# Head stacks copied from SBUF to SBUF, rows of maxima by transfer, norms in groups of four tiles, and the causal mask on GpSimd

## The chip, the cores and the metric

The kernel runs on all 8 cores of one Trainium2 chip as one launch. The metric is the device time of an execution in microseconds (us), that of the slowest core. Every core holds the whole sequence of one of the two batches for the later stages, and writes two of its eight token tiles (128 tokens each) at the end. A measurement is compared with this kernel on the same chip.

## The reference, cut to what matters

Six blocks follow one another, each on a normalised input: a mixture of experts (half weight), a causal attention with a product memory, the same mixture again, a layer with full attention and experts, a windowed attention, and that layer a second time. There are 2 batches of 1024 tokens with 128 columns, and 16 heads of 8 columns.

```python
def _layernorm(x, axis=-1, eps=1e-05):
    return (x - m) / jnp.sqrt(v + eps)
...
    # _L0_attn_ref: causal
    scores = jnp.einsum('bhtd,bhsd->bhts', q, k) * scale
    scores = jnp.where(upper[None, None], -jnp.inf, scores)
    attn = jax.nn.softmax(scores, axis=-1)
...
    # _L1_ffn_ref: full attention, then experts; it norms its input again
    xn = _ln(x, ln1_g, ln1_b)
    scores = jnp.einsum('bqhd,bkhd->bhqk', q, k) / jnp.sqrt(jnp.float32(dh))
...
x = x + 0.5 * _L0_ffn_ref(_layernorm(x), ...)
x = x + _L0_attn_ref(_layernorm(x), ...)
x = x + 0.5 * _L0_ffn_ref(_layernorm(x), ...)
x = x + 0.5 * _L1_ffn_ref(_layernorm(x), ...)
x = x + _L1_attn_ref(_layernorm(x), ...)
x = x + 0.5 * _L1_ffn_ref(_layernorm(x), ...)
```

## The kernel before, in words

**Stages.** PLAN (L534) lists them: experts on all 16 tiles (2 batches), causal attention on both batches (16 jobs), experts on the core's own 8 tiles, the full layer (attention of 8 jobs, then experts), the windowed attention (8 jobs), and the layer once more for the core's two tiles ("quarter", 8 jobs), where the norm still covers ten tiles (eight of keys, two of its own). The engines run one program each and meet at semaphores. Each program walks the same list of events, which schedule() (L179) writes out.

**A job** is a pair of heads. Each has a stack of 48 rows in QS and KS (64 partitions apart): q and k are split into three bf16 parts whose product pairs (six groups of 8 rows) give scores of nearly f32 precision. Three more rows hold the maxima, so that the score product comes out with the maximum already taken off. For a job TensorE makes "max" units, products of queries by keys (max_part, L1055), from which VectorE takes row maxima into negmax (L1756). GpSimd splits these into three bf16 parts ("split", L800 to L803, into negparts). TensorE transposes negparts tile by tile ("rows", L1190, 8 transposes of 128x128 in a causal job), and ScalarE copies two pieces of 3x1024 from the bank into rows 32 to 34 of each head's stack in QS (L1437). Then come the "scores" chunks, keys by queries (score_part, L1090). In the causal stage each diagonal block of a chunk then gets a mask added by products of constants (mask_pair, L1052, "later_query"). ScalarE takes exponentials of two heads at once (L1425, 128x1024) into one of four PT buffers, three of which are the memory of Qp (so they print as Qp). TensorE multiplies them by V (L1125, "values"), two chunks behind the scores. After a job's last chunk ScalarE takes the sums (L1431) and TensorE gathers them (L1134).

A causal job has 9 chunks and 12 max units, a full one 16 and 16, a window one 2 and 4, a quarter one 4 and 4. In the window stage the events between the last scores of job 2 and the next rows read: scores(2,1), values(1,1), take(1), max(4, unit 1), rows(3). In the other stages the rows of job j+1 come ahead of the last scores of job j.

**Stacks.** The projections leave the parts in Qp and Kp, columns of a head on 8 partitions. stacks (L642) is on SP's queue: when a batch's Q parts are ready, and again when its K parts are, it issues six stores to q_stack_dram and k_stack_dram, one per product group. It waits until all have landed, and loads three jobs ahead, four loads of 51 rows per job (Q and K of two heads, L652). Once the last scores of a job are made, the load of the job three later follows. fix_rows (L630) writes constant rows at the kernel's start.

**Norms.** layer_norm (L1520, VectorE) does all tiles at once: statistics (L1526), their aggregate, an add of eps (L1532), a square root on ScalarE (L1294), a reciprocal, and a scaling per tile (L1539) that signals after every four tiles. The two layers with full attention norm twice in a row, X to LX and LX to XN. LX is also what the output is added to (add_out_bias on GpSimd, L744).

## Time and profile before

| | us |
|---|---|
| median of 3 runs (lowest to highest) | 1490.2 (1478.25 to 1492.39) |
| the profiled execution | 1492.57 |
| its span on the slowest core (others from 1481.9) | 1490.7 |

| stage, us of the span | PE busy | DVE | ACT | POOL |
|---|---|---|---|---|
| causal jobs, 350 to 620 | 236.9 | 203.9 | 172.7 | 28.5 |
| full jobs, 862 to 1040 | 155.1 | 134.1 | 140.7 | 8.8 |

The stages end, in the profiled execution, at about 253 (first experts), 644 (causal attention), 799 (second experts), 1062 (full attention), 1190 (its experts), 1316 (window), 1435 (quarter attention) and 1490. PE is TensorE, DVE VectorE, ACT ScalarE, POOL GpSimd, SP the engine whose queue carries the transfers. In a timeline each row is a run of equal instructions: start, busy us, engine, line, operation, tiles with shapes, count, and in brackets the idle time before and what ended it. The chain of waits follows the work back from the end of the span, always to what released it.

### The profile page before, as it was taken

The numbers are of one execution on the slowest core, as the hardware profiler recorded it, in microseconds if no ns is written. First come the engines' busy times: TensorE is split into PE (matmuls) and PEld (weight loads), VectorE is DVE, ScalarE is ACT, GpSimd is POOL, SyncE is SP. The second block draws the span as 40 slices with busy tenths as digits, with TensorE's granted clock in tenths as the row PEclk, the third lists the DMA queues.
The fourth block names the chain that finished last, engine by engine and source line by source line (L and its number), as shares of the span: only waits on it lengthen the run. The fifth ranks groups of instructions, "written<-read, shape, count | busy, mean of one in ns | idle before, by whom it ended". The sixth has DMA issues, their size and how long they took to land.

```text
span 1490.7 us, 26782 instructions; the slowest of 8 cores (1481.9 to 1490.7 us)
## 1 busy us (share of the span) xinstructions
PE 1168.6 (78%) x11319; PEld 798.9 (54%) x11319; DVE 757.2 (51%) x1580; ACT 694.4 (47%) x901; POOL 123.9 (8%) x285
## 2 busy tenths in 40 slices
PE   3899997807888888959996388888799946753767
PEld 3799997403444444557995022222599824441347
DVE  5222223678777777553224588784422244354543
ACT  2444443604666666724332077788444314422553
POOL 3000000382200000000000000000000001100100
PEclk9999999857999999968886589999799969856779
DMA  5000000320000000010100300010011031002013
GB/s 125 8 29 15 29 19 1 112 98 13 25 24 25 25 24 25 2 36 15 43 22 0 123 12 13 24 41 1 8 32 41 22 110 49 25 5 82 31 36 96
DMA packets 47722, 54.69 MB, mean 37 GB/s; under 512 B 4721, under 2 KB 28418, under 8 KB 47602
## 3 DMA queue, kind: packets, MB, share of 16 engines
q1 hardware_dynamic: 47602, 52.97, 11.2%
q8 instruction: 90, 1.47, 0.4%
q14 instruction: 30, 0.25, 0.1%
HBM read 37.38 MB, written 15.58 MB: 36 GB/s over the span
## 4 chain that ended last, share of the span: by engine, by line
PE 57%; DVE 20%; DMA 7%; ACT 6%; issue 5%; POOL 2%; SPq 2%; ACTq 0%; DVEq 0%
PE pO L943 17%; PE banks L930 13%; DVE negmax L1756 11%; PE pO L1125 6%; DMA KS<-k_stack_dram 5%; PE banks L1090 3%; PE banks L1068 3%; PE pO L846 2%; PE pO L1139 2%; ACT QS L1437 2%; ACT Qp L1425 2%; PE banks L1190 1%; PE banks L1052 1%; DVE W L1773 1%; PE banks L989 1%
## 5 line engine op out<-in xcount | busy, mean ns | idle before, releaser
L1756 DVE TENSOR_REDUCE negmax<-banks 128x2 f32<-128x1024 f32 (+4 forms) x384 | 398.8, 1065 | 192.5 <-PE banks L1068 102.4
L1346 ACT ACTIVATE hidden<-banks,bias 128x512 f32<-128x512 f32 (+1 forms) x300 | 191.5, 662 | 263.9 <-PE banks L930 260.5
L1425 ACT ACTIVATE Qp<-banks 128x1024 f32<-128x1024 f32 x240 | 244.7, 1025 | 123.7 <-PE banks L1052 81.0
L943 PEld LDWEIGHTS pO<-W,hidden 128*128 128x128 f32 x2256 | 274.9, 200 | 5.5 <-issue 0.6
L943 PE MATMUL pO<-W,hidden 128*128 128x128 f32 x2256 | 275.9, 283 | 0.4 <-issue 0.4
L1637 DVE SCALAR_TENSOR_TENSOR X<-pO,coef,X 128x128 f32<-128x128 f32 x282 | 79.8, 344 | 344.0 <-PE pO L943 344.0
L1068 PE MATMUL banks<-KS,QS 64*128 64x512 bf16 x704 | 136.4, 395 | 126.8 <-DVE negmax L1756 52.4
L930 PE MATMUL banks<-XS,W1S 128*128 128x512 f32 (+1 forms) x900 | 223.8, 400 | 11.2 <-DVE W1S L1665 8.6
L930 PEld LDWEIGHTS banks<-XS,W1S 128*128 128x128 f32 x900 | 166.8, 200 | 41.3 <-issue 7.0
L1068 PEld LDWEIGHTS banks<-KS,QS 64*128 64x128 bf16 x704 | 34.7, 95 | 235.8 <-issue 104.5
L1125 PE MATMUL pO<-Qp,VJ 128*32 128x256 f32 (+1 forms) x2208 | 159.2, 371 | 0.6 <-ACT Qp L1425 0.6
L1090 PE MATMUL banks<-QS,KS 64*128 64x512 bf16 (+3 forms) x768 | 123.7, 354 | 27.0 <-DVE negmax L1756 16.2
L1437 ACT ACTIVATE QS<-banks 3x1024 bf16<-3x1024 bf16 (+1 forms) x80 | 71.0, 887 | 132.7 <-PE banks L1190 131.7
L1425 ACT ACTIVATE PT<-banks 128x1024 f32<-128x1024 f32 x80 | 82.0, 1025 | 54.5 <-PE banks L1052 35.8
L1052 PE MATMUL banks<-halves 64*128 64x64 bf16 (+3 forms) x1216 | 94.4, 237 | 0.0
L1125 PEld LDWEIGHTS pO<-Qp,VJ 128*32 128x32 f32 x2208 | 52.6, 114 | 46.9 <-issue 19.6
L846 PE MATMUL pO<-const,XN 128*128 128x128 f32 x84 | 22.1, 433 | 68.8 <-DVE XN L1539 52.7
L1090 PEld LDWEIGHTS banks<-QS,KS 64*128 64x128 bf16 x768 | 34.0, 96 | 77.0 <-DVE negmax L1756 34.1
L1052 PEld LDWEIGHTS banks<-halves 64*128 64x128 bf16 x1216 | 58.7, 99 | 20.5 <-issue 2.5
L846 PEld LDWEIGHTS pO<-const,XN 128*128 128x128 f32 x84 | 14.9, 216 | 74.4 <-DVE XN L1539 41.6
L1125 PE MATMUL pO<-PT,VJ 128*32 128x256 f32 (+1 forms) x736 | 50.4, 352 | 0.4 <-ACT PT L1425 0.3
L800 POOL CAST negparts<-negmax 128x16 bf16<-128x16 f32 (+1 forms) x40 | 9.7, 242 | 346.0 <-DVE negmax L1760 346.0
(232 smaller groups left out, 973.6 us busy)
## 6 DMA issues: line engine op xcount, KB each, us to landing
W<-in_L_ffn_W_dram SPq DMA_DIRECT2D x64, 256.0 KB, 3.1
KS<-k_stack_dram SPq DMA_DIRECT2D x80, 108.4 KB
k_stack_dram<-Kp SPq DMA_DIRECT2D x30, 272.0 KB, 4.0
QS<-q_stack_dram SPq DMA_DIRECT2D x64, 102.0 KB
q_stack_dram<-Qp SPq DMA_DIRECT2D x24, 256.0 KB, 3.7
X<-in_L_attn_x_dram SPq DMA_DIRECT2D x4, 256.0 KB, 4.9
W<-in_L_ffn_rW_dram SPq DMA_DIRECT2D x4, 256.0 KB, 3.1
hidden<-in_mask_consts_dram SPq DMA_DIRECT2D x4, 128.0 KB
```

What stands on the lines that cost most here:

```text
L846: ins = pe.transpose(bank[:, q * P:(q + 1) * P], a, ident)
L930: ins = pe.matmul(pU[c][:, 0:w], W1S[k][wp][:, c * P:(c + 1) * P], XS[xp][:, blk, 0:w], start=(m == 0), stop=(m == 2))
L943: ins = pe.matmul(y[:, r * P:(r + 1) * P], hidden[u % 2][:, c, r * P:(r + 1) * P], W2[k][:, c, :], start=(c == 0), stop=(c == FC - 1))
L1052: ins = pe.matmul(o[m], selected(hh, m), mask, start=False, stop=(m == 1), skip_group_check=True)
L1068: ins = pe.matmul(o[:, 0:w], Q[:, t * P:(t + 1) * P], K[:, WIN + at:WIN + at + w], start=True, stop=not last, skip_group_check=True)
L1090: ins = pe.matmul(o[:, x:x + count * P], K[:, WIN + kt * P:WIN + (kt + 1) * P], Q[:, q * P:(q + count) * P], start=(x == 0), stop=not caus ...
L1125: ins = pe.matmul(o, w, tiles, start=(c == 0 and m == 0), stop=(c == mode.H - 1), skip_group_check=True)
L1346: act.activation(hidden[u % 2][:, c, 0:w], pU[c][:, 0:w], ACT.Gelu, bias=bias1[k][:, c:c + 1]).then_inc(gelu_done, 1)
L1425: act.activation(PT[at % PT_RING], pair.rearrange("p h f -> p (h f)"), ACT.Exp, scale=SCALE).then_inc(exp_done, 1)
L1437: ins = act.activation(QS[j % BUFFERS][at:at + PARTS, 0:mode.QW], rows[at:at + PARTS, 0:mode.QW], ACT.Copy)
L1637: ins = dve.scalar_tensor_tensor(X[:, t, :], pO[u % 2][:, r * P:(r + 1) * P], coef[:, e, t:t + 1], X[:, t, :], ALU.mult, ALU.add)
L1756: dve.tensor_reduce(dst, src, AX_X, ALU.max, negate=True).then_inc(a_free, 1)
```

## The change

Four parts:

1. **Stacks.** The two DRAM tensors, their stores, fix_rows and the waits on them are gone. load now copies from Qp and Kp straight into QS and KS, SBUF to SBUF: per head and tensor three transfers (group rows 0 to 23, 24 to 39, 40 to 47), so twelve per job, where a part that serves several groups is broadcast. The loads of the first two jobs are issued for Q as soon as Q's parts are ready, then for K. PT no longer shares Qp's memory: it is PT, a new PT_more, and two halves of XN.
2. **Rows of maxima.** negparts becomes 128x48, so TensorE makes one transpose and ScalarE one copy (48x128) into max_rows. SP then issues two transfers per job, which lay it out as three rows per head at rows 48 to 50 of QS. SP walks the schedule for this: a load follows the last scores of its job in the order of the events, rows stand where "rows" stands. The first scores of a job wait for these transfers (rows_in). The max units read 48 rows, the scores 51.
3. **Norms.** layer_norm goes quad by quad (four tiles): spreads of the next quad, then the scaling of the one before. Where two norms followed each other (twice), one pass makes both factors from the variance and scales X straight to XN. LX is made by GpSimd in add_out_bias.
4. **Causal mask.** The mask products of the causal scores are gone. After the exponentials of a chunk with a diagonal block (8 blocks per job), GpSimd runs affine_select over 128 x 2 x 128 of PT, which writes zeros where the key is later than the query, and the values of that chunk wait for it (diagonal_cleared).

```diff
+Q_GROUPS = [(0, 3), (0, 2), (0, 1)]
+K_GROUPS = [(0, 1), (1, 1), (2, 1)]
+GROUP_ROWS = [(0, 3), (3 * DH, 2), (5 * DH, 1)]
...
-        PT = [Qp[k][:, :, :].rearrange("p b t -> p (b t)").bitcast(F32) for k in range(PARTS)] + [PT_own[:, :]]
+        PT = [PT_own[:, :], PT_more[:, :], XN_all[:, 0:SEQ], XN_all[:, SEQ:2 * SEQ]]
...
             def stacks(mode):
+                def load(j, which):
+                    k, b = j % BUFFERS, 2 * j // HEADS
+                    parts, groups, dst, w = (Kp, K_GROUPS, KS, PADDED) if which else (Qp, Q_GROUPS, QS, mode.QW)
+                    src = 1 if mode.kind == "quarter" and not which else b
+                    for hh in range(2):
+                        at = (2 * j + hh) % HEADS * DH
+                        for (part, count), (row, copies) in zip(groups, GROUP_ROWS):
+                            into = dst[k][STACK * hh + row:STACK * hh + row + copies * DH, 0:w]
+                            held = parts[at:at + DH, part:part + count, src, 0:w]
+                            if count < copies:
+                                held = held.broadcast_to([DH, copies, w])
+                            sp.dma_start(into, held).then_inc(stack_in[k], 16)
...
-                        for grp in range(6):
-                            rows = HEAD_ROWS[grp]
-                            sp.dma_start(dst[b, :, rows.start:rows.stop, 0:w], parts[part_of[grp]][:, src, 0:w])\
-                              .then_inc(stack_stored, 16)
-                    sp.wait_ge(stack_stored, n.stored)
-                for j in range(BUFFERS, mode.jobs):
-                    sp.wait_ge(st_ready, n.g + mode.H * (j - BUFFERS + 1))
-                    load(j)
+                for which in range(2):
+                    sp.wait_ge(parts_ready, n.parts + which + 1)
+                    for j in range(2):
+                        load(j, which)
+                for which in range(2):
+                    load(2, which)
+                for what, j, x in mode.schedule():
+                    if what == "rows":
+                        sp.wait_ge(rows_ready, n.a + j + 1)
+                        rows = PARTS * mode.TQ
+                        for hh in range(2):
+                            at = STACK * hh + ROWS
+                            sp.dma_start(QS[j % BUFFERS][at:at + PARTS, 0:mode.QW].rearrange("m (t q) -> m t q", q=P),
+                                         max_rows[j % 2][rows * hh:rows * (hh + 1), :]).then_inc(rows_in[j % 2], 16)
+                    elif what == "scores" and x == mode.H - 1 and j + BUFFERS < mode.jobs:
+                        sp.wait_ge(st_ready, n.g + mode.H * (j + 1))
+                        for which in range(2):
+                            load(j + BUFFERS, which)
...
                 pool.wait_ge(xn_ready, n.xn)
+                if mode.kind in ("full", "quarter"):
+                    for t in mode.out_tiles:
+                        ins = pool.tensor_scalar(LX[:, t, :], X[:, t, :], mv[:, t, 0:1], rstd[:, t, 0:1], ALU.subtract, ALU.mult)
...
+                    elif what == "scores" and mode.diagonals[x]:
+                        pool.wait_ge(exp_done, n.g + at + 1)
+                        for col in mode.diagonals[x]:
+                            block = PT[at % PT_RING].rearrange("p (h f) -> p h f", h=2)[:, :, col:col + P]
+                            pool.affine_select(block, block, [[0, 2], [1, P]], ALU.is_ge, 0.0, 0, -1).then_inc(diagonal_cleared, 1)
...
-                for kt, q, count, x in mode.chunks[c]:
-                    if causal and q == kt:
-                        ins = mask_pair([[o[:, x:x + P // 2], o[:, x:x + P]] for _, _, o in heads], "later_query",
-                                        [slice(0, P // 2), slice(0, P)])
...
+                        if mode.diagonals[x]:
+                            pe.wait_ge(diagonal_cleared, mode.cleared[H] * j + mode.cleared[x + 1])
...
-                        for t in range(mode.TQ):
-                            ins = pe.transpose(rows[:, t * P:(t + 1) * P], negparts[:, t, :], identb)
+                        pe.transpose(pair[0:rows, 0].bitcast(BF16)[:, 0:P], negparts[:, 0:rows], identb).then_inc(rows_out, 1)
...
-                        for hh in range(2):
-                            at = STACK * hh + MAXROW
-                            ins = act.activation(QS[j % BUFFERS][at:at + PARTS, 0:mode.QW], rows[at:at + PARTS, 0:mode.QW], ACT.Copy)
+                        act.activation(max_rows[j % 2][0:rows, :], pair[0:rows, 0].bitcast(BF16)[:, 0:P], ACT.Copy).then_inc(rows_ready, 1)
...
+            def layer_norm(src, dst, tiles, twice=False):
+                def spreads(quad):
+                    for t in quad:
+                        ins = dve.bn_stats(stats[:, t, :], src[:, t, :])
...
+                    if twice:
+                        dve.tensor_scalar(held[:, :, 1], var, 1.0 + EPS, EPS * EPS, ALU.mult, ALU.add)
+                    dve.tensor_scalar(held[:, :, 0], var, EPS, None, ALU.add).then_inc(var_ready, 1)
+                def normed(quad):
+                    dve.wait_ge(std_ready, n.std)
+                    link(dve.reciprocal(tiles_of(rstd, quad)[:, :, 0:1 + twice], tiles_of(spread, quad)[:, :, 0:1 + twice]))
+                    for t in quad:
+                        ins = dve.tensor_scalar(dst[:, t, :], src[:, t, :], mv[:, t, 0:1], rstd[:, t, twice:twice + 1],
+                    ins.then_inc(xn_ready, 1)
+                for m, quad in enumerate(quads(tiles)):
+                    spreads(quad)
+                    if m:
+                        normed(quads(tiles)[m - 1])
+                normed(quads(tiles)[-1])
...
-                    layer_norm(X, LX, arg.normed, False)
-                    layer_norm(LX, XN, arg.normed)
+                    layer_norm(X, XN, arg.normed, True)
```

## Rows read from the trace of the kernel before

**Rows 1.** The page's part 4: the chain that ended last, by line

```profile
PE pO L943 17%; PE banks L930 13%; DVE negmax L1756 11%; PE pO L1125 6%; DMA KS<-k_stack_dram 5%; PE banks L1090 3%; PE banks L1068 3%; PE pO L846 2%; PE pO L1139 2%; ACT QS L1437 2%; ACT Qp L1425 2%; PE banks L1190 1%; PE banks L1052 1%; DVE W L1773 1%; PE banks L989 1%
```

**Rows 2.** Timeline, starts of full, window, quarter: start, us, queue or engine, idle before

```profile
823.40 4.96 SPq L664 DMA_DIRECT2D k_stack_dram<-Kp  x6
...
839.85 1.47 PE L1068 MATMUL banks<-KS,QS 64*128 64x512 bf16 x6 [18.32 <-DMA KS<-k_stack_dram]
...
1208.74 4.75 SPq L664 DMA_DIRECT2D k_stack_dram<-Kp  x6
...
1225.05 0.51 PE L1062 MATMUL banks<-KS,QS 64*128 64x192 bf16 x4 [12.59 <-DMA KS<-k_stack_dram]
...
1343.54 3.94 SPq L664 DMA_DIRECT2D k_stack_dram<-Kp  x6
...
1358.19 1.46 PE L1068 MATMUL banks<-KS,QS 64*128 64x512 bf16 x6 [15.67 <-DMA KS<-k_stack_dram]
```

**Rows 3.** Chain of the window stage: start, us, engine, tile, line

```profile
1236.26 0.34 PE banks L1062 x4
...
1274.80 0.50 PE banks L1062 x4
...
1291.69 1.04 PE pO L1134 x32
1292.73 0.58 PE pO L1108 x32
```

**Rows 4.** DMA view, 1190 to 1320 us in 40 slices

```profile
GB/s 0 0 0 0 27 305 331 328 21 76 76 77 76 84 3 59 79 0 46 79 12 60 81 5 57 78 0 48 82 13 0 5 0 0 5 0 5 0 0 0
```

**Rows 5.** Timeline, norms of the start and of the full stage

```profile
10.71 3.26 DVE L1532 TENSOR_SCALAR mv<-mv 128x16 f32<-128x16 f32 x1
...
799.83 1.65 DVE L1526 BATCH_NORM_STATS2 stats<-X 128x6 f32<-128x128 f32 x8
...
802.87 2.14 DVE L1539 TENSOR_SCALAR LX<-X,mv,rstd 128x128 f32<-128x128 f32 x8
```

**Rows 6.** Timeline, one issue on SP's queue

```profile
1238.02 0.30 SPq L652 DMA_DIRECT2D KS<-k_stack_dram  x1
```

**Rows 7.** DMA issues: count, size of each, median us from issue to landing

```profile
k_stack_dram<-Kp SPq DMA_DIRECT2D x30, 272.0 KB, 4.0
...
out_dram<-X SPq DMA_DIRECT2D x1, 128.0 KB, 1.8
```

**Rows 8.** Timeline, around the maxima's rows of one causal job

```profile
543.00 1.02 ACT L1425 ACTIVATE PT<-banks 128x1024 f32<-128x1024 f32 x1 [1.08 <-PE banks L1052]
...
545.59 0.27 POOL L803 TENSOR_TENSOR negparts<-negrest,negparts 128x16 bf16<-128x16 f32 x1
...
546.41 0.64 PE L1125 MATMUL pO<-PT,VJ 128*32 128x128 f32 x16
...
547.56 0.61 PE L1190 MATMUL banks<-masks,negparts 128*128 128x128 bf16 x8
...
548.20 2.04 ACT L1437 ACTIVATE QS<-banks 3x1024 bf16<-3x1024 bf16 x2 [0.66 <-PE banks L1190]
...
551.44 0.39 PE L1090 MATMUL banks<-QS,KS 64*128 64x512 bf16 x2 [0.61 <-ACT Qp L1425]
```

**Rows 9.** Chain of that causal job

```profile
551.83 0.09 PE banks L1052 x4
```

**Rows 10.** Groups of GpSimd's instructions by line and shape

```profile
L779 POOL COPY VJ<-VW 128x256 f32<-128x256 f32 x8 | 3.1, 397 | 51.7 <-PE pO L1134 36.5 <-DVEq L1725 15.3
...
L764 POOL TENSOR_TENSOR prod<-hidden 128x256 f32<-128x256 f32 x6 | 8.1, 1357 | 0.4
```

**Rows 11.** Timeline, around the maxima's rows of one full job

```profile
954.77 0.62 PE L1190 MATMUL banks<-masks,negparts 128*128 128x128 bf16 x8
...
959.33 0.39 PE L1090 MATMUL banks<-QS,KS 64*128 64x512 bf16 x2 [0.31 <-DVE negmax L1756]
```

More of the change, by code:

```diff
@@ L174, in __init__ @@
         self.H, self.U = len(self.chunks), len(self.units)
+        self.diagonals = [[x for kt, q, _, x in chunk if kt == q and kind == "causal"] for chunk in self.chunks]
+        self.cleared = [sum(len(a) for a in self.diagonals[:c]) for c in range(self.H + 1)]
         self.lead, self.rows_lead = {"causal": (0.45, 0.2), "full": (0.3, 0.15)}.get(kind, (0.8, 0.4))
@@ L229 @@
 class Count:
-    v = s = a = g = o = p = u = xn = xt = coef = coefT = picks = vp = aot = jobs = rows = xs = projections = first = 0
-    stored = parts = s_in = step = var = std = gate = gexp = bias1 = slot = 0
+    v = s = a = g = o = p = u = xn = xt = coef = coefT = picks = vp = aot = jobs = xs = projections = first = splits = 0
+    parts = s_in = step = var = std = gate = gexp = bias1 = slot = 0
     def __init__(self):
-        self.w, self.w2, self.loads = [0, 0], [0, 0], [0] * BUFFERS
+        self.w, self.w2, self.loads, self.rows = [0, 0], [0, 0], [0] * BUFFERS, [0, 0]
 def build(nc, d, out):
@@ L458, in build @@
         negparts_ready, rows_ready = sem("negparts_ready"), sem("rows_ready")
+        rows_in = [sem(f"rows_in_{k}") for k in range(2)]
         rows_out = sem("rows_out")
@@ L565, in parts_of @@
             off = (WIN if which else 0) + at
-            return [p[:, b, off:off + width] for p in (Kp if which else Qp)]
+            return [(Kp if which else Qp)[:, m, b, off:off + width] for m in range(PARTS)]
         def pair_products(engine, lines, dst, g):
@@ L676, in stacks @@
                 n.g += mode.H * mode.jobs
+                n.a += mode.jobs
                 for k in range(BUFFERS):
                     sp.wait_ge(stack_in[k], 16 * n.loads[k])
+                for k in range(2):
+                    sp.wait_ge(rows_in[k], 16 * n.rows[k])
             for kind, arg in PLAN:
@@ L791, in attention @@
                 tq = mode.TQ
-                for what, j, _ in mode.schedule():
+                for what, j, x in mode.schedule():
                     if what == "job" and mode is CAUSAL and j < NT // 4:
@@ L807, in attention @@
                         copy_v(mode, j + 2, j % 2)
-                n.rows += mode.jobs
+                n.splits += mode.jobs
                 n.o += mode.jobs
+                n.g += mode.H * mode.jobs
             for kind, arg in PLAN:
@@ L1086, in score_part @@
                     return mask_pair(outs, "window_queries", [slice(0, WQ)] * 2)
-                causal = mode.kind == "causal"
                 for kt, q, count, x in mode.chunks[c]:
@@ L1219, in attention @@
                 n.o += mode.jobs
-                n.rows += mode.jobs
+                n.splits += mode.jobs
                 n.jobs += mode.jobs
@@ L1292, in s_take, with norm_turn @@
                 return pO[k % 2][:, :]
-            def deviation(tiles):
-                n.var += 1
-                act.wait_ge(var_ready, n.var)
-                act.activation(tiles_of(std, tiles), tiles_of(mv, tiles)[:, :, 1], ACT.Sqrt).then_inc(std_ready, 1)
-            def norm_turn(tiles, gb=None):
-                deviation(tiles)
+            def norm_turn(tiles, gb=None, twice=False):
+                for quad in quads(tiles):
+                    n.var += 1
+                    act.wait_ge(var_ready, n.var)
+                    held = tiles_of(spread, quad)[:, :, 0:1 + twice]
+                    act.activation(held, held, ACT.Sqrt).then_inc(std_ready, 1)
                 for quad in quads(tiles):
@@ L1411, in attention @@
             def attention(mode):
-                act.wait_ge(stack_stored, n.stored)
                 H = mode.H
@@ L1431, in attention @@
                     elif what == "rows":
[L1432 to L1438 removed]
+                        rows = 2 * PARTS * mode.TQ
+                        act.wait_ge(rows_out, n.splits + j + 1)
+                        act.activation(max_rows[j % 2][0:rows, :], pair[0:rows, 0].bitcast(BF16)[:, 0:P], ACT.Copy).then_inc(rows_ready, 1)
                 n.g += H * mode.jobs
                 n.p += H * mode.jobs
[L1441 removed]
+                n.splits += mode.jobs
             def out_proj(mode):
```

134 lines of the change are left out of this document (43 added, 91 removed).

## The prediction

> **What bounds the kernel now.** First the chain that ended last, on the page [rows 1]. It is a chain of TensorE with two lines of the experts on top (L943, L930), which the change leaves alone. What the change touches is smaller: 5% of the span waits for the transfer KS<-k_stack_dram, 2% for ScalarE's L1437, a few per cent lie in the norms. The forecast therefore has to be made stage by stage, and five places matter: the norms, the starts of the attention stages, and the steady jobs of the causal, the full and the two short stages (window, quarter).
>
> Second, the timeline where the three later attentions begin [rows 2]. The last K part is written when its stores are issued: 823.40, 1208.74 and 1343.54. The first maxima run at 839.85, 1225.05 and 1358.19. So 16.4, 16.3 and 14.7 us pass in which TensorE waits, for six stores to DRAM, their landing, and the loads back. In the causal stage the memory products cover this, and I count no start there.
>
> Third, the chain in the window stage [rows 3]: four periods from the first maxima of one job to those of the next take 38.5 us, 9.6 each. The DMA row of the same stage [rows 4] reads about 330 GB/s while stacks are stored and 76 to 84 while they are loaded; one job's 400 KB at 76 are 5.3 us, plus issue and landing. This stage, and the quarter stage like it, waits for loads.
>
> **The norms.** In the full stage the first of two passes begins at 799.83 and has scaled its tiles at 805.01, 5.2 us: statistics 1.65, scaling 2.14, the other 1.4 small operations and a wait for ScalarE [rows 5]. The change drops one pass and cuts the other into two quads, so some of the small operations come twice, while the wait is covered by the other quad: -5.2 + 0.5 = -4.7. The quarter stage does ten tiles: a pass is 1.4 + 1.25 x 3.8 = 6.2, three quads cost 1.1, -5.1. A single norm has nothing removed: I take +1.1 for sixteen tiles, four quads (twice), +0.2 for eight (twice). At the kernel's start an add of 128x16 took 3.26 us [rows 5], most of that more than such an add can be inside the 1.4 above; GpSimd's memsets ran until then. The first quads now meet those memsets earlier, and the quads behind them have more left to do: +2.5, between 0 and +4. Sum -4.7. The LX tiles that move to GpSimd (eight operations, 2.5 us if each is near a copy) lie under the projection; without that cover they would cost those 2.5.
>
> The Trainium skill, SBUF — State Buffer, section Who interferes with whom, says that a VectorE operation in a two-port mode and a GpSimd operation shut each other out for the whole instruction. The 3.26 us agree; by it the start would lose about what I take.
>
> **The starts.** An issue on SP takes 0.30 us [rows 6], about 0.34 with the gap behind it. Q's blocks are projected before K's, so the twelve issues of two jobs' Q stacks (4.1 us) go out while K is made; if none did, each start would lose 4.1. The first job's K stacks are six issues, 2.1 us. For landing I have 1.8 us (128 KB) and 4.0 (272 KB) [rows 7]; the last piece carries 17 KB, so I take 2.1. The first maxima then stand 4.2 us behind K instead of 16.4 and 14.7: -12.2 in full, -10.5 in quarter. In window VectorE is busy with V some 5 us after K: -11.3. Sum -34.0; with 4.0 for landing -28, with Q late as well -16.
>
> **A job of the causal stage** [rows 8]. Eight transposes start at 547.56, two ScalarE copies of 1024 columns follow (2.04), then the exponentials behind them, and at 551.44 the next job's scores. After the change: one transpose (0.1), one copy of 128 columns (0.25, between an eighth of 1.02 and 1.02), SP's wake and two issues (0.7), landing 2.0 (1.8 to 4.0). That is 550.6, and TensorE's own work lasts until about then: -0.85 per job; with a landing of 4.0 it is +1.2. The mask of one chunk of scores stands with 0.09 us on the chain [rows 9]; eight are removed per job, some five in stretches where TensorE sets the pace: -0.5 (0 to -0.7).
>
> GpSimd's selection covers 128x256 numbers. The nearest rows are a copy of that size, 0.40, and a product of that size, 1.36 [rows 10]; I take 0.6, as it has one input. It is hidden if it ends before the values of its chunk. The exponentials at 543.00 end at 544.02 and their values start at 546.41, so 2.4 us are free [rows 8]. But GpSimd's order puts the split of the maxima ahead, which ends at 545.86: the selection behind it ends at 546.5 to 547.3. +0.2 (0 to +0.8). In all -1.15 per job, 15 jobs, -17.3. The bounds reach from -30 (both copies count in full) to +20.
>
> **A job of the full stage.** From the transposes at 954.77 to the next scores at 959.33 are 4.6 us [rows 11]. With one transpose, a small copy behind the exponentials that run, and the transfer, the rows land near 958.1; the maxima on VectorE would hold those scores until 957.9. -1.2 for seven jobs, -8.4; a landing of 4.0 makes it +0.7 each.
>
> **A job of the window stage** gets worse, by the order on SP's queue. The schedule puts the last scores of job j ahead of the rows of job j+1, and there SP loads job j+3: twelve issues now, 3.6 to 4.1 us, and the rows stand behind them although they are ready some 1.5 us after the scores. Then 0.6 for their issues, 2.0 to land, and on TensorE scores, gather, values, two maxima and scores again: gather and values are 1.6 [rows 3], the rest I put at 2.9. 10.8 against 9.6 for five jobs, some 0.4 for the last two: +6.5 (-4 to +15). In quarter the rows come ahead of the load, and twelve issues and a landing, 6 us, are about what four issues and a 5 us transfer were: -1 (-6 to +4).
>
> The Trainium skill, DMA: Bandwidth & Descriptors, section Why a DMA increments its semaphore by 16 and not by 1, lets a transfer use only as many engines as divide the outer sizes of both sides: three for 51 rows, eight for the new 8, 16 and 24. The 76 GB/s agree with three engines beside sixteen at 330. By it the new load would run near 200 GB/s, below its issue time, and the sum would stay.
>
> **The sum** is -4.7 - 34.0 - 17.3 - 8.4 + 6.5 - 1 = -58.9. The profiled execution took 1492.6 (span 1490.7 and 1.9 around it), 2.4 above the median of the runs shown. 1492.6 - 58.9 = 1433.7; I give 1434.
>
> **Rivals.**
> The rows land late. If the small transfers land in 4.0 us, every job waits 2 more: 31 in causal, 14 in full, 14 in window, 8 in quarter, 67 in all. 1501, within 1% of before. For it: the row of 4.0; against: that row carries 272 KB, these 6. 0.10.
>
> GpSimd becomes the bound: the slower side. A job of 17 us holds 8 selections and 1.9 us of splits and copies; from 1.9 us per selection on GpSimd sets the pace. At 2.5 the job takes 21.9 instead of 18, 16 jobs lose 62 and the gain of 17 is gone: 1434 + 62 + 17 = 1513; at 3.0 it is 1577. For it: no row shows this operation; against: both nearest rows lie below 1.4. 0.10.
>
> The direct stacks start no sooner, since transfers out of eight partitions are slow. At half of 76 GB/s the 610 KB ahead of the first maxima take 16 us, the starts give nothing, and each of ten window and quarter jobs waits some 4.5 more: 1434 + 34 + 45 = 1513. For it: no row has SBUF on both sides; against: stores out of SBUF reach 330 GB/s. 0.06.
>
> The short stages don't suffer and the causal stage gains its bound: 1434 - 8 - 13 = 1413. For it: an issue can take less than 0.30 with fewer rows; against: the order on SP is fixed. 0.15.
>
> **How the numbers follow.** The forecast with the spread of its terms has 0.59; its own range is 1418 to 1455. With the fast case (most of it above 1406) and the mild half of late rows, 1406 to 1474 holds eight in ten. A measurement of this kernel tells about 1%, 15 us, from no change. Faster by more: 0.59 + 0.15 and 0.03 of the late rows, 0.77. Within 1%: the rest of the late rows and 0.03 of the two slow cases, 0.10. Slower: 0.13.
>
> **What would show it.** First maxima some 4 us behind the last K part in full and quarter; in window twelve issues on SP ahead of two small ones, and TensorE waiting for those; selections of about 0.6 us and no long wait of the values for GpSimd; one short ScalarE copy where L1437 had two; one norm pass less in both l1 stages. A selection of 2 us, rows that land after 3 us, or a first load of over 6 us would make the forecast wrong.

## The result, and the profile after

The changed kernel takes 1551.9 us (median), the kernel before 1484.2 on the same chip: a ratio of 1.0447, 95% interval 1.0363 to 1.0532. Forecast were 1434, with 1406 to 1474 as the range. The profiled execution took 1549.06, its span is 1547.3, against 1490.7. Some executions of any of these kernels run some per cent slower, with the cores of one die at a lower clock than the other's; a ratio uses undisturbed executions alone, and where too few of those were left the tables below give none.

Stages, from the first statistics of one norm to those of the next (the first from the start of the span), in us, in the two profiled executions:

| stage | before | after | difference |
|---|---|---|---|
| first experts | 253.8 | 258.2 | +4.4 |
| causal attention | 398.7 | 407.9 | +9.1 |
| second experts | 147.3 | 131.7 | -15.5 |
| full attention | 258.7 | 240.0 | -18.7 |
| its experts | 132.1 | 132.2 | 0 |
| window attention | 130.5 | 178.7 | +48.2 |
| quarter attention | 116.9 | 147.1 | +30.2 |
| last experts | 52.8 | 51.5 | -1.3 |

The loss lies in the two short stages: they lose 78.4 us, more than the 56.6 by which the span grew. The second experts' 15.5 us are none of the change: TensorE's granted clock there was 0.81 on every core before (700 to 795 us) and 0.98 to 1.00 after (710 to 795). The profiled execution of e3 below, which has the same code there as the changed kernel, took 148.0, with 0.81 on cores 2 and 3 and 0.98 to 1.00 on the other six.

The chain that ended last, by line, on the page of after (what answers to [rows 1]). SP's own issues are on it with 9% (L637, stacks) and 2% (L657, rows of maxima), the landing of the rows with 4%; the wait for KS<-k_stack_dram and ScalarE's two copies are gone.

```profile
PE pO L945 16%; PE banks L932 12%; DVE negmax L1757 11%; SPq L637 9%; PE pO L1126 5%; DMA QS<-max_rows 4%; PE banks L1074 3%; PE banks L1095 3%; PE pO L1140 2%; SPq L657 2%; PE banks L1054 2%; DVE XN L1537 1%; DVE W L1774 1%; PE banks L991 1%; PE pO L848 1%
```

The starts of the full, window and quarter stages, timeline of after ([rows 2] before). The last K part was written at 817.7, 1188.3 and 1365.7. In the full stage SP was still issuing Q's twelve copies then (813.66 + 9.04), and K's began 5 us later; the other two starts look alike. The first maxima stand 11.3, 10.9 and 10.8 us behind K, against 16.5, 16.4 and 14.7 before (last K parts at 823.3, 1208.7 and 1343.5).

```profile
813.66 9.04 SPq L637 DMA_DIRECT2D QS<-Qp  x12
822.74 8.59 SPq L637 DMA_DIRECT2D KS<-Kp  x12
828.97 1.46 PE L1074 MATMUL banks<-KS,QS 48*128 48x512 bf16 x6 [14.86 <-DMA KS<-Kp]
...
1193.00 8.60 SPq L637 DMA_DIRECT2D KS<-Kp  x12
1199.22 0.50 PE L1068 MATMUL banks<-KS,QS 48*128 48x192 bf16 x4 [7.88 <-DMA KS<-Kp]
...
1370.34 8.53 SPq L637 DMA_DIRECT2D KS<-Kp  x12
1376.50 1.46 PE L1074 MATMUL banks<-KS,QS 48*128 48x512 bf16 x6 [12.17 <-DMA KS<-Kp]
```

The price of those issues, by source line of after: minimum, median and maximum in ns. It is 0.69 us, 0.72 with the gap behind it (8.60 for twelve); [rows 6] showed 0.30. It hardly depends on what is copied: the copies of 8 rows, which need no broadcast, are the minimum of 0.65, those of 24 rows take 0.70, and a copy of 4 KB costs what one of 17 KB does.

```profile
L637 SPq DMA_DIRECT2D QS<-Qp x240: 647/687/1372, 280.3 to 1463.6; - x120
L637 SPq DMA_DIRECT2D KS<-Kp x240: 647/684/1266, 289.5 to 1467.9; - x120
...
L657 SPq DMA_DIRECT2D QS<-max_rows x80: 694/736/795, 352.4 to 1483.4; - x80
```

One window job and one quarter job, timeline of after. In the window ScalarE has the rows ready at 1219.5, but SP issues the load until 1226.9, and the scores start at 1229.7; TensorE is idle for 9.8 us. Jobs are 17.9 to 19.3 us apart, the first and the last aside ([rows 3]: 9.6 before). In the quarter stage the rows go first, and TensorE waits 7.35 us for the load (5.8 to 6.0 in the jobs behind it): it lands 1.7 us after the twelfth issue. Jobs are 15.8 us apart (8.5 to 11.2 before).

```profile
1218.16 4.39 SPq L637 DMA_DIRECT2D QS<-Qp  x6
...
1219.27 0.27 ACT L1431 ACTIVATE max_rows<-banks 48x128 bf16<-48x128 bf16 x1
...
1222.59 4.28 SPq L637 DMA_DIRECT2D KS<-Kp  x6
1226.91 1.55 SPq L657 DMA_DIRECT2D QS<-max_rows  x2
...
1229.70 0.61 PE L1089 MATMUL banks<-QS,KS 51*128 51x64 bf16 x16 [9.79 <-DMA QS<-max_rows]
...
1396.68 4.39 SPq L637 DMA_DIRECT2D QS<-Qp  x6
...
1401.12 4.28 SPq L637 DMA_DIRECT2D KS<-Kp  x6
1407.09 0.61 PE L1074 MATMUL banks<-KS,QS 48*128 48x512 bf16 x2 [7.35 <-DMA KS<-Kp]
```

The DMA row of the window stage after (1190 to 1330 us in 40 slices, [rows 4] before) never passes 50 GB/s while stacks are loaded. A job's 396 KB over the 8.7 us of its issues are 46: the issues set this rate.

```profile
GB/s 49 46 48 49 47 49 15 0 28 44 45 6 0 28 47 42 6 0 21 44 50 9 5 0 40 46 33 5 0 28 46 43 6 0 5 4 0 5 4 0
```

Causal jobs, from rows to rows, table of windows (us; then busy us and counts of PE, PEld, DVE, ACT, POOL; granted clock, DMA share, GB/s): one of before, then three of after. At the upper clock a job takes 17.45 (18.16 before). Of after's fifteen periods six last some 19 us or more, at granted clocks of 0.91, 0.83 or, once, 0.70. Before had one such (20.3 at 0.92), and two of 18.7 and 18.9 at 1.00. On this core, the slowest, the long ones give back what the others gain: 275.6 from first to last rows, 273.5 before. Over the eight cores it is 268.8 to 275.6, with a median of 270.2; before it was 273.4 to 273.5 on all of them.

```profile
547.56:565.72 18.16, 15.97 (x229) 8.71 (x230) 13.68 (x21) 11.73 (x12) 1.29 (x5) 1.00 0.08 26
...
408.12:425.57 17.45, 15.17 (x189) 7.33 (x190) 13.69 (x22) 9.98 (x11) 7.29 (x20) 1.00 0.17 26
425.57:444.80 19.23, 16.61 (x189) 7.52 (x190) 15.68 (x28) 9.98 (x11) 4.23 (x14) 0.91 0.16 23
516.20:538.92 22.72, 20.86 (x189) 9.61 (x190) 13.79 (x22) 10.10 (x11) 4.28 (x14) 0.70 0.13 20
```

GpSimd's selection, a group of after ([rows 10] bounded it by 0.40 and 1.36): 0.41 us.

```profile
L804 POOL TENSOR_SCALAR_AFFINE_SELECT XN<-XN 128x256 f32<-128x256 f32 x64 | 25.8, 406 | 85.6 <-ACT XN L1421 85.6
```

### The profile page after: what moved, and what is told of

Read it like the earlier page. It is cut to its first block, busy times and chain, and to the rows that moved or that the text cites. A ratio compares the mean times of both kernels' runs of the same rounds, so it can differ in the third digit from the quotient of the medians.

```text
span 1547.3 us, 25865 instructions; the slowest of 8 cores (1533.3 to 1547.3 us)
## 1 busy us (share of the span) xinstructions
PE 1179.4 (76%) x10575; PEld 773.4 (50%) x10575; DVE 753.0 (49%) x1555; ACT 637.4 (41%) x873; POOL 174.9 (11%) x421
## 4 chain that ended last, share of the span: by engine, by line
PE 53%; DVE 21%; SPq 12%; DMA 6%; ACT 4%; issue 3%; POOL 2%; ACTq 0%; DVEq 0%
PE pO L945 16%; PE banks L932 12%; DVE negmax L1757 11%; SPq L637 9%; PE pO L1126 5%; DMA QS<-max_rows 4%; PE banks L1074 3%; PE banks L1095 3%; PE pO L1140 2%; SPq L657 2%; PE banks L1054 2%; DVE XN L1537 1%; DVE W L1774 1%; PE banks L991 1%; PE pO L848 1%
## 5 line engine op out<-in xcount | busy, mean ns | idle before, releaser
L945 PE MATMUL pO<-W,hidden 128*128 128x128 f32 x2256 | 263.7, 275 | 0.0
L1421 ACT ACTIVATE XN<-banks 128x1024 f32<-128x1024 f32 x160 | 163.8, 1028 | 178.4 <-PE banks L1095 121.6
L1074 PE MATMUL banks<-KS,QS 48*128 48x512 bf16 x704 | 142.6, 409 | 121.1 <-DMA KS<-Kp 59.5
L1095 PE MATMUL banks<-QS,KS 51*128 51x512 bf16 (+3 forms) x768 | 130.1, 373 | 49.0 <-DMA QS<-max_rows 34.9
L1074 PEld LDWEIGHTS banks<-KS,QS 48*128 48x128 bf16 x704 | 35.3, 96 | 235.8 <-issue 113.7
L1126 PE MATMUL pO<-XN,VJ 128*32 128x256 f32 (+1 forms) x1472 | 110.2, 382 | 1.7 <-POOL XN L804 1.3
L1421 ACT ACTIVATE PT_more<-banks 128x1024 f32<-128x1024 f32 x80 | 82.2, 1027 | 60.4 <-PE banks L1095 44.6
L1095 PEld LDWEIGHTS banks<-QS,KS 51*128 51x128 bf16 x768 | 34.7, 99 | 108.9 <-DMA QS<-max_rows 47.0
L1054 PE MATMUL banks<-halves 64*128 64x128 bf16 (+2 forms) x704 | 72.6, 291 | 0.0
L1126 PEld LDWEIGHTS pO<-XN,VJ 128*32 128x32 f32 x1472 | 36.3, 116 | 42.8 <-issue 29.6
L1126 PE MATMUL pO<-PT_more,VJ 128*32 128x256 f32 (+1 forms) x736 | 57.1, 394 | 0.0
L1431 ACT ACTIVATE max_rows<-banks 48x128 bf16<-48x128 bf16 (+1 forms) x40 | 10.7, 268 | 110.4 <-PE banks L1194 110.2
```

The source lines that it names most:

```text
L945: ins = pe.matmul(y[:, r * P:(r + 1) * P], hidden[u % 2][:, c, r * P:(r + 1) * P], W2[k][:, c, :], start=(c == 0), stop=(c == FC - 1))
L1054: ins = pe.matmul(o[m], selected(hh, m), mask, start=False, stop=(m == 1), skip_group_check=True)
L1074: ins = pe.matmul(o[:, 0:w], Q[:, t * P:(t + 1) * P], K[:, WIN + at:WIN + at + w], start=True, stop=not last, skip_group_check=True)
L1095: ins = pe.matmul(o[:, x:x + count * P], K[:, WIN + kt * P:WIN + (kt + 1) * P], Q[:, q * P:(q + count) * P], start=(x == 0), stop=True, sk ...
L1126: ins = pe.matmul(o, w, tiles, start=(c == 0 and m == 0), stop=(c == mode.H - 1), skip_group_check=True)
L1421: act.activation(PT[at % PT_RING], pair.rearrange("p h f -> p (h f)"), ACT.Exp, scale=SCALE).then_inc(exp_done, 1)
```

## The experiments

Theory A: the loss is the price of the stacks' issues on SP, in line with each short job. Rivals: the detour of the rows (B), GpSimd's selection (C). The kernels ran on several chips, each beside the kernel before on the same chip (its medians: 1490.5 for e1 to e4, 1507.8 for e5 to e8, 1525.3 for e9 and e10, 1492.0 for e11), so ratios are compared, and spans in us from the first rows of a stage to its last on the slowest core. For the causal stage the median of the eight cores stands beside it. Each kernel was profiled in one execution.

| kernel | ratio (95%) | causal | of eight | full | window | quarter |
|---|---|---|---|---|---|---|
| before | 1 | 273.5 | 273.5 | 165.4 | 65.1 | 61.7 |
| after | 1.0447 (1.0363 to 1.0532) | 275.6 | 270.2 | 159.5 | 117.7 | 98.9 |
| e1 stacks through DRAM | 0.9908 (0.9853 to 0.9963) | 280.3 | 271.2 | 158.8 | 74.3 | 57.2 |
| e2 ScalarE issues the rows | 1.0452 (1.0328 to 1.0576) | 306.6 | 304.9 | 163.7 | 86.0 | 87.1 |
| e3 rows ahead of the load | 1.0421 (1.0321 to 1.0521) | 269.2 | 271.7 | 159.8 | 110.2 | 97.4 |
| e4 mask on TensorE | 1.0374 (1.0273 to 1.0474) | 263.6 | 266.6 | 159.4 | 117.5 | 99.0 |
| e5 twelve loads from DRAM | one run | 268.8 | 269.6 | 159.4 | 97.3 | 79.5 |
| e6 mask on both | one run | 272.8 | 272.9 | 159.7 | 117.5 | 97.4 |
| e7 before, loads split | none | 278.9 | 275.3 | 165.0 | 61.5 | 51.0 |
| e8 e1 + e3 + e4 | none | 263.7 | 264.1 | 158.3 | 70.6 | 59.7 |
| e9 without the third copy | 1.0133 (1.0047 to 1.0219) | 271.1 | 272.5 | 159.9 | 97.3 | 82.7 |
| e10 e8, two queues | 0.9777 (0.9713 to 0.9841) | 264.3 | 266.5 | 158.7 | 67.6 | 57.3 |
| e11 no mask | two runs | 266.0 | 265.9 | 159.7 | 116.1 | 97.3 |

**e1, part 1 undone.** The twelve copies per job go, four loads of 48 rows and the stores to DRAM come back.

```diff
-                            sp.dma_start(into, held).then_inc(stack_in[k], 16)
...
+                            sp.dma_start(dst[k][STACK * hh:STACK * hh + ROWS, 0:w], src[2 * j + hh, :, 0:w])\
...
+                            sp.dma_start(dst[b, :, grp * DH:(grp + 1) * DH, 0:w], parts[:, part_of[grp], src, 0:w])\
...
```

> The changed kernel with part 1 undone: the stacks go through DRAM again (six stores per tensor and batch, four loads of 48 rows per job); the rows of maxima by transfer, the quads of the norms and the selection on GpSimd stay. Theory A (the loss is the price of the copies' issues on SP: twelve of 0.72 us and two of 0.77 for the rows, in line with each short job): the transposes of two window jobs stand again 9 to 10 us apart instead of 18, of two quarter jobs 9 to 10 instead of 16, and the time falls to 1455 to 1480, below the kernel before. Rival B (the detour of the rows by transfer costs the short stages, whatever the stacks do): a window and a quarter job stay 3 us or more above before, and the time is 1500 to 1530. Rival C (GpSimd's selection or the norms cost it): 1530 or more.

The two short stages lose 85 us of span (43.4 and 41.7), and the kernel is some 1% faster than before: A stands for the short stages, and C falls there. B keeps a part: window jobs are 10.3 to 13.3 us apart, not 9 to 10, and the rows still stand behind four issues. That the starts are hardly dearer through DRAM is the surprise: the first maxima stand 12.7, 12.9 and 11.1 us behind K, with direct copies 11.3, 10.9 and 10.8. Quarter jobs take 7.6 us, two of them 9.7, less than before. The DMA issues of e1 (count, KB each, us to landing) point to a reason, which e7 below takes up: a load has 48 rows now, and 102 KB land 2.5 us after their issue.

```profile
KS<-k_stack_dram SPq DMA_DIRECT2D x80, 102.0 KB, 2.5
...
QS<-q_stack_dram SPq DMA_DIRECT2D x64, 96.0 KB, 2.6
```

**e2 and e3, the order on SP.** e2 takes the rows' transfers off SP, e3 puts them first in the window stage.

```diff
 e2: in ScalarE's program, behind its copy into max_rows
+                        act.wait_ge(rows_ready, n.splits + j + 1)
...
+                            act.dma_start(QS[j % BUFFERS][to:to + PARTS, 0:mode.QW].rearrange("m (t q) -> m t q", q=P), ...)
 e3: in SP's program, window stage only
+                        if events[m + 1][0] == "rows":
+                            events[m], events[m + 1] = events[m + 1], events[m]
```

> The changed kernel, but ScalarE's own queue issues the two transfers of the rows of maxima, right after its copy; SP issues loads alone. Theory A with the order on SP: in the window stage the rows no longer stand behind twelve issues, and the period falls from 18.3 to 9 to 11 us (the issues of a load alone are 8.7); in the quarter stage, where the rows already stood ahead, it falls by the 1.5 of two issues, 15.8 to about 14.3; the time is 1480 to 1500. Rival B (landing of the rows is what is late, 1.9 us and more, whoever issues): both periods fall by under 2 us, and the time stays above 1530.

> The changed kernel, but in the window stage SP issues the rows of the next job ahead of the load that follows the last scores of the job; all else stays. Theory A with the order on SP: the period becomes what SP issues, 8.7 + 1.5 and some waiting, 10.5 to 12.5 instead of 18.3, so 1551.9 falls by 35 to 50, to 1500 to 1517; the quarter stage stays at 15.8. Rival B: the period stays above 16.

Both totals missed. In e2 quarter jobs took 14.2 us, as expected, and window jobs 12 to 14, above the 9 to 11 expected; but in the causal stage ScalarE's issues stand in front of the exponentials. In its timeline two of them end at 474.83, and the exponentials whose scores were done at 473.67 start 1.2 us late. The stage lost 31 us. Jobs at the upper clock were only 0.4 us longer (17.8); most of the loss is in jobs of 19.4 to 23.2 at granted clocks of 0.71 to 0.91. A row transfer's issue costs ScalarE as much as SP: median 0.73.

```profile
473.28 0.39 PE L1089 MATMUL banks<-QS,KS 51*128 51x512 bf16 x2
473.33 1.50 ACTq L1429 DMA_DIRECT2D QS<-max_rows  x2
...
474.93 1.02 ACT L1415 ACTIVATE PT_more<-banks 128x1024 f32<-128x1024 f32 x1 [1.63 <-PE pO L1120]
```

In e3 the window's jobs came down to 17.1 only, above the 16 that was to speak for B. But the wait is another: in its timeline TensorE waits for the load before it gets to the rows: max units of job j+2 precede the rows of job j+1 in its program, and their load is issued only after the scores of job j-1. So the load's issues are in the chain wherever the rows stand.

```profile
1252.72 4.28 SPq L637 DMA_DIRECT2D KS<-Kp  x6
...
1258.77 0.50 PE L1074 MATMUL banks<-KS,QS 48*128 48x192 bf16 x4 [4.05 <-DMA KS<-Kp]
...
1263.20 0.28 PE L1200 MATMUL banks<-masks,negparts 128*48 128x128 bf16 x1
...
1263.81 1.54 SPq L663 DMA_DIRECT2D QS<-max_rows  x2
```

**e9 and e5, the number of issues and their source.**

```diff
 e9
-                        for (part, count), (row, copies) in zip(groups, GROUP_ROWS):
+                        for (part, count), (row, copies) in zip(groups[:2], GROUP_ROWS[:2]):
 e5: e1's loads, cut
+                            for row, copies in GROUP_ROWS:
+                                sp.dma_start(dst[k][STACK * hh + row:STACK * hh + row + copies * DH, 0:w],
+                                             src[2 * j + hh, row:row + copies * DH, 0:w]).then_inc(stack_in[k], 16)
```

> The changed kernel without the third transfer of each head and tensor (the 8 rows 40 to 47): it leaves out the sixth product of parts, the smallest, and issues eight transfers per job in place of twelve; all else stays, and 5/6 of the bytes move. Theory A (the issues stand in line with a short job, 0.72 us each): window and quarter jobs are both 2.9 us shorter (18.3 to 15.4, 15.8 to 12.9), the starts about 3 us each, and the time falls by 40 to 55, to 1497 to 1512. Rival B (bytes or landings set the pace): the jobs fall by a sixth of 5 us or less, under 1 us, and the time by under 15.

> The kernel of e1 (stacks through DRAM), but each load of 48 rows is cut into three of 24, 16 and 8 rows, so that a job has twelve issues as in the changed kernel, with DRAM as their source. Theory A1 (an issue is dear because both ends are SBUF): the issues take about 0.3 to 0.4 us each, 4 to 5 us a job; quarter jobs stay under 9 us (7.6 in e1), window jobs go to 12 to 14 (rows behind them), and the time is 10 to 25 above e1. Theory A2 (any such issue costs 0.7 once there are many of them): quarter jobs near 14 us and window jobs near 17, 50 or more above e1.

e9 leaves out the sixth product of parts and with it the third copy of each head and tensor. It confirms A by its slope: four issues fewer, 2.9 us at 0.72 each, take 2.5 us off a quarter job (15.8 to 13.3), 2.8 off a window job (18.6 to 15.8 in the mean of the middle five), and 3% off the kernel, for a sixth of the bytes. In the quarter stage TensorE waits 3.51 us for the load where after had 5.8 to 7.4.

```profile
1424.28 2.87 SPq L637 DMA_DIRECT2D KS<-Kp  x4
...
1429.28 0.61 PE L1074 MATMUL banks<-KS,QS 48*128 48x512 bf16 x2 [3.51 <-DMA KS<-Kp]
```

In e5 twelve copies of the same rows out of DRAM cost 0.42 each, so the price belongs to the pair SBUF to SBUF more than to the count. The source's pattern alone is not the reason: the copies of 8 rows, which are plain on both sides, take 0.65 out of SBUF and 0.44 out of DRAM. A1's size was too hopeful all the same. Quarter jobs take 12.3 us on the slowest core, not under 9, and the two short stages 45 us more than in e1, where 10 to 25 was expected; twelve issues of 0.42 are still 5 us per job, and nothing here shows what makes up the rest.

```profile
L637 SPq DMA_DIRECT2D QS<-q_stack_dram x240: 301/417/1530, 306.2 to 1470.7; - x120
L637 SPq DMA_DIRECT2D KS<-k_stack_dram x240: 264/417/1711, 307.5 to 1472.1; - x120
```

**e7, the loads of the kernel before.** If 48 rows load so much faster, the stall that the change was to remove had another way out.

```diff
-                            sp.dma_start(dst[k][STACK * hh:STACK * hh + LOAD_ROWS, 0:w], src[2 * j + hh, :, 0:w])\
+                            sp.dma_start(dst[k][STACK * hh:STACK * hh + ROWS, 0:w], src[2 * j + hh, 0:ROWS, 0:w])\
...
+                            sp.dma_start(dst[k][STACK * hh + ROWS:STACK * hh + LOAD_ROWS, 0:w], src[2 * j + hh, ROWS:LOAD_ROWS, 0:w])\
...
```

> The kernel before with one edit: each load of 51 rows is two, of 48 and 3 rows, eight issues per job in place of four. Theory E (a load of 51 rows is slow by its count of rows: 76 to 84 GB/s before, where the loads of 48 rows in e1 land 102 KB in 2.5 us): window jobs fall from 9.1 to 8 to 9, quarter jobs from 9.3 to 7.5 to 8.7, the starts by 2 to 4 us each, in all 15 to 30 faster than before. Rival (it was the amount of data): eight issues in place of four cost 1.2 us a job, 0 to 15 slower.

E stands: with the same bytes and twice the issues, window attention takes 120.9 us instead of 130.5, quarter attention 103.6 instead of 116.9, and the first maxima stand 12.2 to 12.8 us behind the first K store instead of 14.7 to 16.5. The 15 to 30 us that were expected of the whole kernel are not shown: its times on that chip give no ratio. The DMA row of its window stage (1200 to 1330 us) shows the first loads at 154 GB/s, twice the 76 of [rows 4].

```profile
GB/s 59 0 0 0 0 5 0 0 0 0 0 144 304 344 206 154 153 90 8 0 71 66 54 78 5 40 98 5 33 100 5 115 23 5 0 5 0 0 5 0
```

The Trainium skill, DMA: Bandwidth & Descriptors, section Why a DMA increments its semaphore by 16 and not by 1, gives a transfer as many engines as divide both outer sizes, up to sixteen: three for 51 rows, sixteen for 48. The direction agrees; the rate did not rise by the ratio of engines.

**e4, e6 and e11, the mask.** e4 puts the products back in place of the selection, e6 has both, e11 neither.

```diff
 e4 and e11: nothing selected, no wait
-        self.diagonals = [[x for kt, q, _, x in chunk if kt == q and kind == "causal"] for chunk in self.chunks]
+        self.diagonals = [[] for chunk in self.chunks]
 e4 and e6: the products again
+                    if causal and q == kt:
+                        ins = mask_pair(..., "later_query", [slice(0, P // 2), slice(0, P)])
```

> The changed kernel with part 4 undone: the causal mask is added by TensorE's products again, GpSimd selects nothing. Theory A, where the selection of 0.41 us is hidden and the removed products were worth 0.1 us in some five of eight places: a causal job is 0.3 to 0.7 us longer than the 17.4 of the changed kernel, the time 1555 to 1565. Rival C (the values wait for GpSimd, or TensorE's gaps there cost it clock): the time falls by 8 or more, below 1544.

> The changed kernel with the mask made twice: TensorE's products as before, and GpSimd's selection with its wait as after. Theory D (the removed products had kept TensorE at its upper clock; the granted clock in the causal jobs was 0.92 to 0.95 with the selection alone and 0.96 to 0.98 in e4): jobs of 17.6 us without those of 19 and 22, 263 to 267 us from the first rows to the last, granted clock 0.96 or more. Rival C (the values wait for GpSimd): 269 to 277 us, as in the changed kernel.

> The changed kernel with no causal mask at all: neither TensorE's products nor GpSimd's selection with its wait; it leaves the mask out of the causal attention, all else stays. Long causal jobs (19 us at a granted clock of 0.91, 22.7 at 0.70, against 17.45 at 1.00) cost the changed kernel some 12 us over e4. Theory D (the products, taken away, were what had kept the clock): the long jobs stay, the granted clock from the third job on stays at 0.93 to 0.98 over the cores, first to last rows 269 to 277 us. Rival C (the wait for GpSimd opens the gaps): jobs of 17.3 to 17.5 without long ones, clock 0.98 to 1.00 as in e4, 260 to 264 us. The window and quarter jobs stay at 18 and 15.8 in both.

e4 contradicts theory A's figure, which had it slower than the changed kernel. A job at the upper clock is 0.17 us longer (17.6; 0.3 to 0.7 was expected), but fewer jobs are long: the stage takes 263.6 to 268.6 us over the eight cores, after 268.8 to 275.6. The ratio, 1.0374 against 1.0447, is too close to tell the two apart by total time.

e6 and e11 decide which of the two edits does it, if all eight cores are read and not the slowest alone. With products and selection (e6) the median of the cores is 272.9, with neither (e11) 265.9; D (the missing products) had asked for 263 to 267 and 269 to 277, C (the selection) for 269 to 277 and 260 to 264. The other kernels agree, those on the same chip too: with the selection 269.6 to 272.5 (after, e1, e3, e5, e9; e2 is disturbed by its issues), without it 264.1 to 266.6 (e4, e8, e10). So most of the long jobs go with the selection and its wait, which cost 4 to 6 us of the stage, and the products protect nothing that shows: D falls. C is not exact either, since e11 still has two or three long jobs on every core where C had none. The first and last start of the sixteen rows, core 0 of after, e4, e6 and e11:

```profile
L1194 PE MATMUL banks<-masks,negparts x16: 216/216/270, 353.6 to 622.7; 128*48 128x128 bf16 x16
...
L1199 PE MATMUL banks<-masks,negparts x16: 216/216/274, 350.7 to 617.6; 128*48 128x128 bf16 x16
...
L1199 PE MATMUL banks<-masks,negparts x16: 216/216/270, 356.4 to 629.6; 128*48 128x128 bf16 x16
...
L1194 PE MATMUL banks<-masks,negparts x16: 216/216/273, 351.6 to 617.9; 128*48 128x128 bf16 x16
```

How a selection of 0.41 us brings the clock down is not shown. In the timeline of after, the engine waited 1.07 us for the rows some 5 us before one such fall, and then for maxima that stood behind VectorE's line products; the granted clock fell to 0.5, the lower of the two levels (1.2 in place of 2.4 GHz), at 505.55, and eight value products took 1.03 us instead of 0.64.

```profile
500.44 0.39 PE L1095 MATMUL banks<-QS,KS 51*128 51x512 bf16 x2 [1.07 <-DMA QS<-max_rows]
500.56 2.17 DVE L568 TENSOR_TENSOR hidden<-VW 128x384 f32<-128x384 f32 x6
...
502.09 0.64 PE L1126 MATMUL pO<-XN,VJ 128*32 128x256 f32 x8
...
505.43 1.03 PE L1126 MATMUL pO<-PT,VJ 128*32 128x256 f32 x8
```

**e8 and e10, what is left when the dear parts go.** e8 is e1 with the edits of e4 and e3; e10 adds that ScalarE issues the second row transfer in the two short stages only.

```diff
 e10
-                        for hh in range(2):
+                        for hh in range(1 if mode.kind in ("window", "quarter") else 2):
...
+                        if mode.kind in ("window", "quarter"):
...
+                            act.dma_start(QS[j % BUFFERS][to:to + PARTS, 0:mode.QW].rearrange("m (t q) -> m t q", q=P),
+                                          max_rows[j % 2][rows // 2:rows, :]).then_inc(rows_in[j % 2], 16)
```

> The kernel of e1 (stacks through DRAM, loads of 48 rows, rows by transfer, quads of norms) with the mask back on TensorE as in e4 and, in the window stage, the rows issued ahead of the loads as in e3. By theories A and D: the causal jobs take 263 to 268 us from first to last rows instead of 280 in e1, the window jobs fall from 10.3 to 9 to 10, the rest as in e1: 1445 to 1465, 2 to 3% under the kernel before. If the gains don't add, it stays at the 0.99 of e1.

> The kernel of e8 (stacks through DRAM, loads of 48 rows, mask on TensorE, rows of maxima by transfer, quads of norms, rows ahead of loads in the window stage), and in the two short stages ScalarE's queue issues the second of the two row transfers beside SP's first. By theory A the rows land one issue, 0.7 us, earlier: window jobs 9.3 to 9.8 instead of 10.2, quarter jobs 7 to 8; 1450 to 1470, 1.5 to 3% under the kernel before. If ScalarE's wait for its own copy costs as much as it saves, window jobs stay at 10.2.

e8's causal jobs came out as forecast (263.7), its window jobs did not: 9.1 to 11.7 us, mostly 10.2. With four short issues the order hardly matters. Its total missed the 1445 to 1465 expected (1488.1 in the profiled execution), and its times on that chip give no ratio. e10 is 2.2% faster than before (0.9777, 0.9713 to 0.9841), within the 1.5 to 3% expected, and has the lowest ratio here; window jobs lie between 8.5 and 11.3 us, not 9.3 to 9.8, and how much of the gain over e8 is the second queue was not measured on one chip.

## Why the prediction was wrong

**The step that failed** is "An issue on SP takes 0.30 us [rows 6], about 0.34 with the gap behind it". That row is a load out of DRAM. Copies from SBUF to SBUF took 0.69, 0.72 with the gap, and the row transfers 0.77 with theirs. The warning stood in rows that were used for something else: the six stores out of SBUF in [rows 2] took 4.96, 4.75 and 3.94 us, 0.66 to 0.83 each. Nor did 0.30 hold for twelve loads in a row: in the timeline of before those from 831.38 on began at 0.27 and ended so:

```profile
839.44 1.62 SPq L652 DMA_DIRECT2D KS<-k_stack_dram  x1
```

Four terms hang on that price.

- Window jobs: +6.5 forecast, +52.6 measured (117.7 - 65.1). The mechanism, rows behind twelve issues, was right; "twelve issues now, 3.6 to 4.1 us" was 8.7. A second wait was overlooked: TensorE's max units of job j+2 need the same load before the rows of job j+1 (e3).
- Quarter jobs: -1 forecast, +37.2 measured. The "twelve issues and a landing, 6 us" were 10.4.
- The starts: -34.0 forecast, -5.2 - 5.5 - 3.9 = -14.6 measured. Q's issues did not fit under K's projection (9.0 us), K's first six took 4.3, and landing 1.9. The bound "with Q late as well -16" came near.
- The causal rows: two issues of 0.77 in place of 0.3 each. That the way from ScalarE's copy to the scores still came out (2.8 us, 2.7 forecast) is luck: the scores start 1.2 us after the second issue, where 2.0 was put for the landing.

**What was right.** ScalarE's copy takes 0.27 us (0.25 forecast), the selection 0.41 (0.6), and no long wait for it shows. The full stage's jobs gave -6.0 (-8.4). Its norm took 10.4 us from the first statistics to the last scaling before and 5.6 after, the quarter's 12.5 and 7.2: -4.8 and -5.3, as forecast (-4.7 and -5.1). LX on GpSimd took 6.3 us in the full stage where 2.5 were estimated. It was hidden but for one effect: the addition behind it ran into a cast on VectorE, which took 1.67 us instead of 0.43 and held Q's copies back by 1.2. The start lost 4.4 us (2.5), by another mechanism than the one forecast: the first quads' additions took 0.17 and 0.19 us beside GpSimd's memsets, but VectorE then waited 6.4 us for ScalarE's first square root, with the later quads' statistics behind that wait. The scalings ended 2.3 us later, and the gate's products behind them ran at the lower clock at first (6.04 us instead of 3.81).

**The causal term** had the right sign per job and was wrong in sum. -0.7 per job at the upper clock (-1.15 forecast) would be -10.5; the long periods made it +2.1 on the slowest core, -3.3 in the median of the eight. That the clock could fall in jobs that had run at 1.00 before (from the third on) was no part of the sum. The mask alone, -0.5 + 0.2 per job in the forecast, cost some 3.5 us in all (270.2 against e4's 266.6).

These terms add up on the two slowest cores: -14.6 + 2.1 - 6.0 + 52.6 + 37.2 make 71.3; the norms, with +1.2 for the causal one, -4.5; the end of the causal stage took 38.8 us instead of 34.0, +4.8, from a cause that stays open; the second experts -15.5. That is +56.1, of 56.6 between the two spans.

**The rivals.** "The direct stacks start no sooner" had the right stages and the right sign at 0.06, with 1513, but another mechanism: landings are short, and e9 shows that issues, not bytes, set the pace. Late rows and GpSimd as the bound (0.41) did not occur. What spoke for the fast case, "an issue can take less than 0.30 with fewer rows", does not hold in e7: 3 rows take 0.30 there as 48 do. The case that lacked a chance of its own was the plain one: the same schedule with a dearer issue. With the 0.83 of [rows 2] in place of 0.34 for twelve issues, 6 us more, the same working would have put window jobs at 17 us and quarter jobs at 15, and the sign would have turned; with 0.66, the cheapest of the three, most of the gain would have been gone.

## What to carry to other kernels

Price a transfer's issue by the nearest row with the same two ends, not by the cheapest issue of the trace, and multiply by the issues that one job's chain must see: the twelve copies cost nothing in the full stage's jobs of 22.9 us, and set the pace of the short ones. Before a slow transfer is rerouted, look at what makes it slow: cutting 51 rows into 48 and 3 took 23 us off the two short stages with a few lines. A gain per job at the upper clock is not yet a gain per stage: the clock can give it back. And read such a stage on all cores: between after and e4 the slowest cores differ by 12 us there, the medians of eight by 3.6.

## What the runs showed of the hardware that was not expected

- An issue from SBUF to SBUF costs about 0.69 us of the issuing queue, 0.65 for 8 rows and 0.70 for 24, for 4 KB as for 17 KB; the row transfers cost 0.74 on SP and 0.73 on ScalarE (e2). Out of DRAM the median was 0.30 (51 rows, and 48 or 3 in e7) to 0.42 (e1, e5), and single loads behind others took up to 1.7 in the kernel before. What sets it between these was not tried.
- A load of 48 rows lands 102 KB in 2.5 us, where loads of 51 rows ran at 76 to 84 GB/s [rows 4].
- While GpSimd added a 128x1024 tile (2.71 us), a cast on VectorE that takes 0.43 took 1.67. The Trainium skill, SBUF — State Buffer, section Who interferes with whom, describes such shutting out. The trace of after shows it in this one of eighteen such casts, beside the 3.26 of [rows 5] before; the first quads' additions (128x4) took 0.17 and 0.19 beside GpSimd's memsets, and show none.
